# Low halves of the probabilities in steps 1 to 12: from two engines to GpSimd alone

## The chip, the cores and the metric

The kernel runs on all eight cores of one Trainium2 chip, two of the sixteen batches on each, with the weights repeated. Each core has five engines with queues of their own: PE (TensorE, matmuls), DVE (VectorE), ACT (ScalarE), POOL (GpSimd) and SP (SyncE, which issues most transfers). They meet only at semaphores, which the program sets by hand. The time of a run is that of the slowest core, in device microseconds; shown is the median of several runs.

## The reference, cut to what matters

```python
def _L0_xattn_ref(x, context, ...):            # 16 heads of 64, one k and v for all heads
    xn, cn = layer_norm(x, ln_g, ln_b), layer_norm(context, cln_g, cln_b)
    q = (xn @ Wq).reshape(b, n, HEADS, DIM_HEAD).transpose(0, 2, 1, 3) * scale
    k, v = split(cn @ Wkv)                      # 1601 keys
    attn = jax.nn.softmax(jnp.einsum('bhid,bjd->bhij', q, k), axis=-1)
    out = jnp.einsum('bhij,bjd->bhid', attn, v)
    out = out.transpose(0, 2, 1, 3).reshape(b, n, INNER) @ Wo
    ff = xn @ Wff1
    h, gate = ff[..., :FF_INNER], ff[..., FF_INNER:]
    return out + jax.nn.silu(gate) * h @ Wff2

x = x + jnp.tanh(g_xattn[0]) * _L0_xattn_ref(_layernorm(x), ctx_1024, ...)   # x: 16 x 256 x 128
x = x + jnp.tanh(g_ffn[0]) * _L0_ffn_ref(_layernorm(x), ...)                 # 8 experts, the best 2 weighed
```

Everything is float32. The attention of 256 tokens and 16 heads over 1601 keys is nearly all of the work that concerns the change.

## The kernel before

**Rounds and steps.** A core handles its two batches in eight rounds, four for each batch; a round has four heads, so 4 x 256 = 1024 query columns (`GC`), and goes over the 1601 keys in 13 steps of 128 keys (`KT`; the last step has 65). That makes 104 steps (`NS`), numbered through. Steps 0 to 12 are the first round.

**A step.** PE makes the scores of 128 keys by 1024 queries in two halves of 512 columns (L1375, L1376), two steps ahead of their use. ACT takes the exponential of each half twice: once rounded to float16 into `PH` (L562, L573) and once in float32 into `P32` (L569, L577); each adds one to `exp_done`, so four in a step. The low half of the probabilities is `PL = P32 - PH` in float16. PE then weighs the values with them in eight groups of 128 queries, each of three matmuls: high times high, high times low, low times high (L1399, L1401, L1403). With these splits float16 matmuls give float32-like results.

**Who makes PL.** DVE subtracts columns 0 to 383 (`LOWD`, L1022) as soon as the first half of P32 is there (`exp_done` two in the step), and adds one to `lo_dve`. GpSimd subtracts columns 384 to 1023 (640 of them, L759) when all four exponentials are done, and adds one to `lo_rest`. In the last 13 steps (`ALONE`) DVE does all of it. PE waits for `lo_dve` before the first group of a step and for `lo_rest` before the fourth. ACT waits for both, two steps back, before it writes the first P32 of a step, since P32 has two buffers; before the second P32 it waits for `lo_rest` again.

**Work beside it.** A planner places side jobs in the steps, in `JOBS[s]`. Most are `max`: one matmul (L1287) that gives the scores of 128 queries against 400 keys of a later round, read by a DVE maximum (L977); their three PSUM banks go round, so PE can't start a side job before the one three back has been read. Steps 0 to 2 have three maxima each; step 3 one output matmul of the gated branch (`ff2`, L1291); steps 4 and 5 four maxima; step 6 one and a query projection (`q`); step 7 the other `ff2`; steps 8 to 11 four; step 12 two. PE does up to two of them between the first scores and the weighing of a step and the rest behind it.

**Other work of the first round.** DVE takes the statistics of the second batch's context in four parts behind the maxima of steps 0 to 3 (L878, called in `beside`). GpSimd waits for the last of these at the head of its step 4 and makes the second moments from them in steps 4 to 9 (L701 to L723), one part ahead of each L759; in step 7 it waits for a first guess of the root that DVE makes at the end of its step 6 (L883, L886). In every second step from step 10 on it normalises two tiles of that context (L732, L734). Before step 0 GpSimd issues the two transfers of the experts' weights, 2 MB each (L693, L694).

**DVE's order** in the loop over s: the low part of step s+1 (L1022), the first maximum, side jobs of step s-1 that are no maxima, the other maxima, at the end of a round the division by the sums (L1045, L1050), then `beside(s)`. Every queue is written out by hand; nothing is reordered.

Of the kernel before, what the change touches and what calls it, by code (L numbers as in the profile page):

```python
# [17 lines left out]
ALU = mybir.AluOpType  # L18
# [23 lines left out]
KT = -(-J // P)  # L42
# [11 lines left out]
NS = R * KT  # L54
# [8 lines left out]
PRING = 4  # L63
SRING = 3
JRING = 3
LOWD = 384
LAG = 2
ALONE = NS - KT
SPLIT_AT = NS - KT - 4
LIFT = 22.0  # L70
MAX_END = 8
# [98 lines left out]
def build(nc, x, ctx_in, ln, gates_in, Wq, Wkv, Wo, Wff1, Wff2, router_wT, w1, w2, out):  # L170
    stack = ExitStack()
    with stack:
# [3 lines left out]
        def sem(name):  # L176
            return stack.enter_context(nc.semaphore(name))
# [37 lines left out]
        P32 = sb("P32", [P, 2, GC])  # L215
        PH = sb("PH", [P, PRING, GC], F16)
        PL = sb("PL", [P, PRING, GC], F16)
# [35 lines left out]
        with nc.sbuf_tensor("w1_raw", [P, E, FF], F32) as w1_raw, nc.sbuf_tensor("w2_raw", [P, E, FF], F32) as w2_raw:  # L253
# [32 lines left out]

        job_mm = sem("job_mm")
        bank_free = [sem(f"bank_free_{i}") for i in range(JRING)]
        scores_done, exp_done, lo_dve, lo_rest, pv_done, o_evac = (
            sem(n) for n in ("scores_done", "exp_done", "lo_dve", "lo_rest", "pv_done", "o_evac"))  # L290

        rw_split, w_hi_done, pick_made, pick_ready, w_split = (
            sem(n) for n in ("rw_split", "w_hi_done", "pick_made", "pick_ready", "w_split"))
# [5 lines left out]


        EXPS = 4

        def half_bank(s, u):

            return PS[:, (2 * s + u) % SRING, :]
# [68 lines left out]
        with nc.Block() as block:  # L374
# [62 lines left out]
            def _(act):  # L437
# [117 lines left out]
                def exps(s, half):  # L555

                    kp = keys_of(s % KT)
                    if half == 0:
                        act.wait_ge(scores_done, 2 * s + 1)
                        if s >= PRING:  # L560
                            act.wait_ge(pv_done, s - PRING + 1)
                        nc.scalar.activation(PH[0:kp, s % PRING, 0:CH], half_bank(s, 0)[0:kp, :], ACT.Exp,  # L562
                                             scale=SCALE).then_inc(exp_done, 1)
                        if s == 1:
                            act.wait_ge(ff_hid, NB)
                        elif s >= 2:
                            act.wait_ge(lo_dve, s - 1)
                            act.wait_ge(lo_rest, s - 1)
                        nc.scalar.activation(P32[0:kp, s % 2, 0:CH], half_bank(s, 0)[0:kp, :], ACT.Exp,  # L569
                                             scale=SCALE).then_inc(exp_done, 1)  # L570
                    else:
                        act.wait_ge(scores_done, 2 * s + 2)
                        nc.scalar.activation(PH[0:kp, s % PRING, CH:GC], half_bank(s, 1)[0:kp, :], ACT.Exp,  # L573
                                             scale=SCALE).then_inc(exp_done, 1)
                        if s >= 2:
                            act.wait_ge(lo_rest, s - 1)
                        nc.scalar.activation(P32[0:kp, s % 2, CH:GC], half_bank(s, 1)[0:kp, :], ACT.Exp,  # L577
                                             scale=SCALE).then_inc(exp_done, 1)

                def gelus(q, half):  # L580
                    if half == 0:
                        act.wait_ge(h_mm, 2 * q + 1)
                        if q >= 2:
                            act.wait_ge(y_mm, q - 1)
                        nc.scalar.activation(hid_hi[:, q % 2, 0, :], half_bank(NS + q, 0), ACT.Gelu).then_inc(gelu_done, 1)
                        if q >= 2:
                            act.wait_ge(h_lo_first, q - 1)
                        else:
                            act.wait_ge(lo_dve, NS - 1 + q)
                            act.wait_ge(lo_rest, NS - 1 + q)  # L590
                        nc.scalar.activation(P32[:, q % 2, 0:CH], half_bank(NS + q, 0), ACT.Gelu).then_inc(gelu_done, 1)  # L591
                    else:
                        act.wait_ge(h_mm, 2 * q + 2)
                        nc.scalar.activation(hid_hi[:, q % 2, 1, :], half_bank(NS + q, 1), ACT.Gelu).then_inc(gelu_done, 1)
                        if q >= 2:
                            act.wait_ge(h_lo_second, q - 1)
                        else:
                            act.wait_ge(lo_rest, NS - 1 + q)
                        nc.scalar.activation(P32[:, q % 2, CH:GC], half_bank(NS + q, 1), ACT.Gelu).then_inc(gelu_done, 1)
# [14 lines left out]
                for s in range(NS + 1):  # L614
                    for half in range(2):
# [4 lines left out]
                        for job, n in JOBS[s - 1] if s and half == 0 else []:  # L620
                            evacuate(job, n)
                        if half == 0 and (s - SPLIT_AT) % 2 and SPLIT_AT <= s < SPLIT_AT + 2 * E:
                            round_expert(s - SPLIT_AT)

# [37 lines left out]
            def _(pool):  # L662
# [91 lines left out]
                def low_probabilities(s):  # L754
                    kp = keys_of(s % KT)
                    if s >= ALONE:
                        return
                    pool.wait_ge(exp_done, EXPS * s + EXPS)
                    nc.gpsimd.tensor_tensor(PL[0:kp, s % PRING, LOWD:GC], P32[0:kp, s % 2, LOWD:GC],  # L759
                                            PH[0:kp, s % PRING, LOWD:GC], ALU.subtract).then_inc(lo_rest, 1)  # L760
# [11 lines left out]
            def _(dve):  # L772
# [245 lines left out]
                def low_probabilities(s):  # L1018
                    kp = keys_of(s % KT)
                    width = LOWD if s < ALONE else CH  # L1020
                    dve.wait_ge(exp_done, EXPS * s + 2)
                    dve.tensor_tensor(PL[0:kp, s % PRING, 0:width], P32[0:kp, s % 2, 0:width],  # L1022
# [48 lines left out]
                def beside(s):  # L1071
# [5 lines left out]
                    if s in (27, 28):  # L1077
# [3 lines left out]
                        dve.tensor_copy(pick[:, half, :], pick32[s - 27]).then_inc(pick_ready, 1)  # L1081
                    if SPLIT_AT <= s < SPLIT_AT + 2 * E:
                        split_experts(s - SPLIT_AT)
                    for b in range(B):
# [17 lines left out]
                for job, n in FIRST[2:]:  # L1102
                    evacuate(job, n)
                for s in range(NS):
                    if s + 1 < NS:
                        low_probabilities(s + 1)
                    else:
                        low_hidden(0)
                    maxes = [x for x in JOBS[s] if x[0][0] == "max"]
                    before = [x for x in (JOBS[s - 1] if s else []) if x[0][0] != "max"]  # L1110
                    last = s % KT == KT - 1
                    first = min(2, len(maxes)) if last else len(maxes)
                    for job, n in maxes[:1] + before + maxes[1:first]:
                        evacuate(job, n)
                    if last:
                        divide(s // KT)
                    for job, n in maxes[first:]:
                        evacuate(job, n)
                    beside(s)
                    if ALONE <= s + 1 < NS:  # L1120
                        low_rest(s + 1)
                    if s == NS - 1:
                        low_second(0)
# [56 lines left out]
            def _(pe):  # L1180
# [197 lines left out]
                def weigh(s, half):  # L1378
                    r, kt = divmod(s, KT)
                    b, kp = r // G, keys_of(kt)  # L1380
                    if kt == 0:
                        if r:
                            pe.wait_ge(o_evac, 2 * (r - 1) + half + 1)
                        else:
                            pe.wait_ge(v_lo, 2)
                        if half == 0 and r == G:
                            for u in range(2):
                                here = AT[("v", u)][1]
                                pe.wait_ge(job_bank(here)[1], here // JRING + 1)
                    if half == 0:  # L1390
                        pe.wait_ge(lo_dve, s + 1)
                    for k in range(4):
                        if half == 0 and k == LOWD // P:

                            pe.wait_ge(lo_rest, s + 1)
                        q = slice((4 * half + k) * P, (4 * half + k + 1) * P)
                        o0 = k * (DH + 1)
                        hi, lo = PH[0:kp, s % PRING, q], PL[0:kp, s % PRING, q]
                        pe.matmul(O[:, half, o0:o0 + DH + 1], hi, VH[0:kp, b, kt, :],  # L1399
                                  start=(kt == 0 and k == 0), stop=False, skip_group_check=True)  # L1400
                        pe.matmul(O[:, half, o0:o0 + DH], hi, VL[0:kp, b, kt, :],  # L1401
                                  start=False, stop=False, skip_group_check=True)
                        mm = pe.matmul(O[:, half, o0:o0 + DH + 1], lo, VH[0:kp, b, kt, :],  # L1403
                                       start=False, stop=(kt == KT - 1), skip_group_check=True)
                    if half == 1:
                        mm.then_inc(pv_done, 1)
# [144 lines left out]
```

## Time and profile before

| | us |
|---|---|
| median of three runs | 401.31 (399.82 to 402.02) |
| the profiled execution | 401.93 |
| span of its slowest core, core 1 | 400.2 |
| spans of all cores | 394.0 to 400.2 |
| PE busy (share of the span) | 346.1 (86%) |
| DVE busy | 318.3 (80%) |
| ACT busy | 300.7 (75%) |
| GpSimd busy | 169.2 (42%) |

The busy times are averages over stages that differ: GpSimd has nothing to do in the last quarter and is at five tenths or more in much of the first half. The timelines below count microseconds from the first instruction of their core, and give for an instruction its start and its duration.

### The profile page before, as it was taken

The numbers are of one execution on the slowest core, as the hardware profiler recorded it, in microseconds if no ns is written. First come the engines' busy times: TensorE is split into PE (matmuls) and PEld (weight loads), VectorE is DVE, ScalarE is ACT, GpSimd is POOL, SyncE is SP. The second block draws the span as 40 slices with busy tenths as digits, with TensorE's granted clock in tenths as the row PEclk, the third lists the DMA queues.
The fourth block names the chain that finished last, engine by engine and source line by source line (L and its number), as shares of the span: only waits on it lengthen the run. The fifth ranks groups of instructions, "written<-read, shape, count | busy, mean of one in ns | idle before, by whom it ended". The sixth has DMA issues, their size and how long they took to land.

```text
span 400.2 us, 9637 instructions; the slowest of 8 cores (394.0 to 400.2 us)
## 1 busy us (share of the span) xinstructions
PE 346.1 (86%) x3802; PEld 275.0 (69%) x3802; DVE 318.3 (80%) x673; ACT 300.7 (75%) x582; POOL 169.2 (42%) x151
## 2 busy tenths in 40 slices
PE   0489796889989899899999999999868789989995
PEld 0355475668877667687788778778646567978894
DVE  2889794678879788987896798797999888686675
ACT  1475764667898799698978879889779889758782
POOL 3206634586877545564674556555541000000000
PEclk9999998989999999999999999999998999999999
DMA  6433292100010002000000100100000000000000
GB/s 156 144 69 108 34 316 74 29 3 0 3 27 2 2 12 60 3 2 14 16 2 2 29 1 2 28 2 2 2 3 2 2 2 2 0 2 0 15 2 14
DMA packets 6585, 11.86 MB, mean 30 GB/s; under 512 B 1290, under 2 KB 4108, under 8 KB 6540
## 3 DMA queue, kind: packets, MB, share of 16 engines
q1 hardware_dynamic: 5196, 6.98, 7.1%
q0 software_dynamic: 1056, 4.19, 3.7%
q8 instruction: 30, 0.49, 0.5%
q14 instruction: 15, 0.12, 0.1%
q10 hardware_dynamic: 288, 0.07, 0.1%
HBM read 8.00 MB, written 0.26 MB: 21 GB/s over the span
## 4 chain that ended last, share of the span: by engine, by line
PE 53%; DVE 17%; ACT 9%; issue 6%; POOL 5%; DVEq 3%; POOLq 3%; DMA 2%; SPq 1%; ACTq 0%
PE PS L1375 8%; PE PS L1287 7%; PE PS L1376 7%; PE PS L1442 5%; PE PS L1399 4%; PE PS L1424 4%; POOL PL L759 4%; DVE PL L1022 4%; PE PS L1403 4%; PE PS L1401 4%; DVE cm L977 3%; DMA ctx_sb<-ctx_dram 2%; PE PS L1241 2%; PE PS L1319 2%; ACT P L577 2%
## 5 line engine op out<-in xcount | busy, mean ns | idle before, releaser
L759 POOL TENSOR_TENSOR PL<-P,PH 128x640 f16<-128x640 f32 (+1 forms) x91 | 133.6, 1469 | 94.3 <-ACT P L577 90.4
L977 DVE TENSOR_REDUCE cm<-PS 128x1 f32<-128x400 f32 x224 | 118.9, 568 | 24.2 <-PE PS L1287 22.7
L1399 PE MATMUL PS<-VH,PH 128*128 128x65 f16 (+1 forms) x832 | 90.8, 197 | 15.6 <-POOL PL L759 7.6
L1399 PEld LDWEIGHTS PS<-VH,PH 128*128 128x128 f16 (+1 forms) x832 | 75.4, 98 | 38.5 <-issue 14.3
L1375 PE MATMUL PS<-QH,K 128*128 128x512 f32 (+1 forms) x208 | 97.6, 469 | 4.0 <-ACT P L577 2.7
L1401 PE MATMUL PS<-VL,PH 128*128 128x64 f16 (+1 forms) x832 | 89.7, 195 | 0.0
L1403 PE MATMUL PS<-VH,PL 128*128 128x65 f16 (+1 forms) x832 | 89.4, 195 | 0.0
L1022 DVE TENSOR_TENSOR PL<-P,PH 128x384 f16<-128x384 f32 (+2 forms) x104 | 73.6, 707 | 15.1 <-ACT P L569 14.6
L1376 PE MATMUL PS<-QL,K 128*128 128x512 f32 (+1 forms) x208 | 83.2, 400 | 0.0
L573 ACT ACTIVATE PH<-PS 128x512 f16<-128x512 f32 (+1 forms) x104 | 63.0, 605 | 22.1 <-PE PS L1376 21.4
L1403 PEld LDWEIGHTS PS<-VH,PL 128*128 128x128 f16 (+1 forms) x832 | 77.4, 99 | 0.0
L1401 PEld LDWEIGHTS PS<-VL,PH 128*128 128x128 f16 (+1 forms) x832 | 77.4, 99 | 0.0
L1287 PE MATMUL PS<-K,QH 128*128 128x400 f32 x224 | 69.4, 366 | 8.8 <-DVE cm L977 7.7
L562 ACT ACTIVATE PH<-PS 128x512 f16<-128x512 f32 (+1 forms) x104 | 64.0, 616 | 10.8 <-PE PS L1376 10.8
L569 ACT ACTIVATE P<-PS 128x512 f32<-128x512 f32 (+1 forms) x104 | 65.0, 625 | 5.3 <-POOL PL L759 3.5
L577 ACT ACTIVATE P<-PS 128x512 f32<-128x512 f32 (+1 forms) x104 | 63.1, 607 | 0.0
L1287 PEld LDWEIGHTS PS<-K,QH 128*128 128x128 f32 x224 | 43.0, 192 | 27.9 <-DVE cm L977 16.0
L1375 PEld LDWEIGHTS PS<-QH,K 128*128 128x128 f32 (+1 forms) x208 | 39.3, 189 | 11.8 <-ACT P L577 5.2
L1376 PEld LDWEIGHTS PS<-QL,K 128*128 128x128 f32 (+1 forms) x208 | 39.6, 190 | 2.1 <-issue 0.7
L1442 PE MATMUL PS<-QH,w_hi 128*128 128x256 f32 x64 | 19.0, 297 | 2.6 <-DVE QL L1033 2.1
L1424 PE MATMUL PS<-z_hi,w_hi 128*128 128x256 f32 x64 | 19.0, 296 | 0.6 <-ACT P L591 0.4
L1191 PE MATMUL PS<-ident,ctx_sb 128*128 128x128 f32 x26 | 5.0, 325 | 15.7 <-DVE ctx_sb L840 15.7
(198 smaller groups left out, 533.5 us busy)
## 6 DMA issues: line engine op xcount, KB each, us to landing
w_raw<-w_dram POOLq DMA_DIRECT2D x2, 2048.0 KB, 16.5
QH<-QH SPq DMA_DIRECT2D x8, 256.0 KB, 2.9
K<-K SPq DMA_DIRECT2D x2, 416.0 KB, 3.9
ctx_sb<-ctx_dram SPq DMA_DIRECT2D x3, 256.0 KB, 6.1
ctx_sb<-ctx_dram SPq DMA_DIRECT2D x1, 768.0 KB, 6.0
wq_sb<-Wq_dram SPq DMA_DIRECT2D x1, 512.0 KB, 8.5
w_raw<-Wff_dram SPq DMA_DIRECT2D x1, 512.0 KB, 8.7
wo_sb<-Wo_dram SPq DMA_DIRECT2D x1, 512.0 KB, 10.3
```

What stands on the lines that cost most here:

```text
L562: nc.scalar.activation(PH[0:kp, s % PRING, 0:CH], half_bank(s, 0)[0:kp, :], ACT.Exp, scale=SCALE).then_inc(exp_done, 1)
L569: nc.scalar.activation(P32[0:kp, s % 2, 0:CH], half_bank(s, 0)[0:kp, :], ACT.Exp, scale=SCALE).then_inc(exp_done, 1)
L577: nc.scalar.activation(P32[0:kp, s % 2, CH:GC], half_bank(s, 1)[0:kp, :], ACT.Exp, scale=SCALE).then_inc(exp_done, 1)
L759: nc.gpsimd.tensor_tensor(PL[0:kp, s % PRING, LOWD:GC], P32[0:kp, s % 2, LOWD:GC], PH[0:kp, s % PRING, LOWD:GC], ALU.subtract).then_inc(lo ...
L977: dve.tensor_reduce(cm[:, m // MC, m % MC:m % MC + 1], bank[:, 0:MCHUNKS[m % MC][1]], AX.X, ALU.max).then_inc(free, 1)
L1022: dve.tensor_tensor(PL[0:kp, s % PRING, 0:width], P32[0:kp, s % 2, 0:width], PH[0:kp, s % PRING, 0:width], ALU.subtract).then_inc(lo_dve, 1)
L1287: mm = pe.matmul(bank[:, 0:w], QH[:, col:col + P], K1[r // G][:, c0:c0 + w], start=True, stop=True)
L1375: pe.matmul(bank, K1[b][:, ks], QH[:, c0:c0 + CH], start=True, stop=False)
L1376: pe.matmul(bank, K2[b][:, ks], QL[:, c0:c0 + CH], start=False, stop=True).then_inc(scores_done, 1)
L1399: pe.matmul(O[:, half, o0:o0 + DH + 1], hi, VH[0:kp, b, kt, :], start=(kt == 0 and k == 0), stop=False, skip_group_check=True)
L1401: pe.matmul(O[:, half, o0:o0 + DH], hi, VL[0:kp, b, kt, :], start=False, stop=False, skip_group_check=True)
L1403: mm = pe.matmul(O[:, half, o0:o0 + DH + 1], lo, VH[0:kp, b, kt, :], start=False, stop=(kt == KT - 1), skip_group_check=True)
```

## The change

A new constant names the steps in which GpSimd makes the whole low part: steps 1 to 12. In these GpSimd waits for the first two exponentials, subtracts columns 0 to 383 and adds one to a new semaphore, `lo_pool`; then it does its 640 columns as before. DVE leaves these steps out. PE and ACT wait, through a new function, for `lo_pool` where the step is one of the twelve and for `lo_dve` elsewhere, whose count is lower by the steps left out. On GpSimd the new instruction stands behind the moments or normalising of its step.

```diff
+POOL_ONLY = range(1, KT)
...
+        def await_low_first(engine, s):
+
+            if s in POOL_ONLY:
+                engine.wait_ge(lo_pool, s - POOL_ONLY[0] + 1)
+            else:
+                engine.wait_ge(lo_dve, s + 1 - len([k for k in POOL_ONLY if k < s]))
...
# ACT, before the first P32 of a step (and likewise before that of the first two experts)
-                            act.wait_ge(lo_dve, s - 1)
+                            await_low_first(act, s - 2)
                             act.wait_ge(lo_rest, s - 1)
...
# GpSimd, low_probabilities(s)
                     if s >= ALONE:
                         return
+                    if s in POOL_ONLY:
+                        pool.wait_ge(exp_done, EXPS * s + 2)
+                        nc.gpsimd.tensor_tensor(PL[0:kp, s % PRING, 0:LOWD], P32[0:kp, s % 2, 0:LOWD],
+                                                PH[0:kp, s % PRING, 0:LOWD], ALU.subtract).then_inc(lo_pool, 1)
                     pool.wait_ge(exp_done, EXPS * s + EXPS)
                     nc.gpsimd.tensor_tensor(PL[0:kp, s % PRING, LOWD:GC], P32[0:kp, s % 2, LOWD:GC],
                                             PH[0:kp, s % PRING, LOWD:GC], ALU.subtract).then_inc(lo_rest, 1)
...
# DVE, loop over s
-                    if s + 1 < NS:
+                    if s + 1 < NS and s + 1 not in POOL_ONLY:
                         low_probabilities(s + 1)
-                    else:
+                    elif s + 1 == NS:
                         low_hidden(0)
...
# PE, weigh(s, half)
                     if half == 0:
-                        pe.wait_ge(lo_dve, s + 1)
+                        await_low_first(pe, s)
```

## Rows read from the trace of the kernel before

**Rows 1.** Cores: span and mean granted clock.
```profile
core 1: 400.2 us, clock 0.985
core 5: 394.0 us, clock 0.993
```
**Rows 2.** Stretch 44 to 90, core 5: busy us (instructions) per engine, PEclk, DMA, GB/s.
```profile
44.00:90.00 46.00, 40.71 (x436) 30.80 (x434) 37.30 (x82) 31.86 (x64) 29.96 (x42) 1.00 0.35 97
```
**Rows 3.** Timeline, DVE, core 5: start, us, instruction, xcount [idle before, releaser].
```profile
49.43 0.55 DVE L1022 TENSOR_TENSOR PL<-P,PH 128x384 f16<-128x384 f32 x1
...
52.30 1.53 DVE L1022 TENSOR_TENSOR PL<-P,PH 128x384 f16<-128x384 f32 x1
...
55.21 0.85 DVE L878 BATCH_NORM_STATS2 stats<-ctx_sb 128x6 f32<-128x128 f32 x4
...
84.33 1.32 DVE L1022 TENSOR_TENSOR PL<-P,PH 65x384 f16<-65x384 f32 x1
...
89.63 0.19 DVE L1045 RECIPROCAL rden<-PS 128x8 f32<-128x8 f32 x1
```
**Rows 4.** Timeline, PE, core 5.
```profile
52.95 0.35 PE L1287 MATMUL PS<-K,QH 128*128 128x402 f32 x1
...
54.37 0.93 PE L1287 MATMUL PS<-K,QH 128*128 128x400 f32 x2 [0.62 <-DVE cm L977]
...
62.09 0.20 PE L1399 MATMUL PS<-VH,PH 128*128 128x65 f16 x1 [0.71 <-POOL PL L759]
```
**Rows 5.** Timeline, GpSimd, core 5.
```profile
52.01 1.41 POOL L759 TENSOR_TENSOR PL<-P,PH 128x640 f16<-128x640 f32 x1 [3.66 <-ACT P L577]
...
59.48 0.46 POOL L701 TENSOR_TENSOR kmean<-stats 128x13 f32<-128x13 f32 x1 [3.77 <-DVE stats L878]
...
60.63 1.40 POOL L759 TENSOR_TENSOR PL<-P,PH 128x640 f16<-128x640 f32 x1 [0.33 <-issue]
...
62.91 1.41 POOL L759 TENSOR_TENSOR PL<-P,PH 128x640 f16<-128x640 f32 x1
...
65.81 1.41 POOL L759 TENSOR_TENSOR PL<-P,PH 128x640 f16<-128x640 f32 x1 [0.31 <-issue]
68.53 0.45 POOL L717 TENSOR_TENSOR kwork<-kroot 128x13 f32<-128x13 f32 x1 [1.31 <-DVE kroot L886]
...
72.73 0.58 POOL L723 TENSOR_TENSOR kroot<-kroot,kwork 128x13 f32<-128x13 f32 x1
73.45 1.40 POOL L759 TENSOR_TENSOR PL<-P,PH 128x640 f16<-128x640 f32 x1
...
78.99 3.07 POOL L759 TENSOR_TENSOR PL<-P,PH 128x640 f16<-128x640 f32 x2
...
83.83 1.40 POOL L759 TENSOR_TENSOR PL<-P,PH 65x640 f16<-65x640 f32 x1
```
**Rows 6.** Timelines, GpSimd and (last row) DVE, core 1.
```profile
41.47 1.27 POOL L684 TENSOR_TENSOR OT<-P,O_sb 128x512 f32<-128x512 f32 x1 [2.35 <-ACT O_sb L504]
...
61.91 0.46 POOL L701 TENSOR_TENSOR kmean<-stats 128x13 f32<-128x13 f32 x1 [3.79 <-DVE stats L878]
...
65.44 1.39 POOL L759 TENSOR_TENSOR PL<-P,PH 128x640 f16<-128x640 f32 x1 [2.71 <-ACT PH L562]
...
74.73 0.45 POOL L717 TENSOR_TENSOR kwork<-kroot 128x13 f32<-128x13 f32 x1 [2.78 <-DVE kroot L886]
...
83.66 0.62 POOL L732 TENSOR_TENSOR ctx_sb<-ctx_sb,kmean 128x256 f32<-128x256 f32 x1
...
96.60 0.20 DVE L1045 RECIPROCAL rden<-PS 128x8 f32<-128x8 f32 x1
```
**Rows 7.** Stretches of core 1 (61 to 74) and core 5 (59 to 60), columns as above.
```profile
61.00:62.00 1.00, 1.00 (x6) 0.90 (x5) 1.00 (x4) 0.12 (x1) 0.09 (x1) 1.00 0.94 266
62.00:74.00 12.00, 8.91 (x97) 7.35 (x96) 5.61 (x12) 6.49 (x13) 6.31 (x12) 0.86 0.06 16
...
59.00:60.00 1.00, 1.00 (x7) 0.89 (x5) 0.86 (x3) 0.00 (x0) 0.52 (x2) 1.00 0.04 12
```

More of the change, by code:

```diff
@@ L288, in build @@
         bank_free = [sem(f"bank_free_{i}") for i in range(JRING)]
-        scores_done, exp_done, lo_dve, lo_rest, pv_done, o_evac = (
-            sem(n) for n in ("scores_done", "exp_done", "lo_dve", "lo_rest", "pv_done", "o_evac"))
+        scores_done, exp_done, lo_dve, lo_pool, lo_rest, pv_done, o_evac = (
+            sem(n) for n in ("scores_done", "exp_done", "lo_dve", "lo_pool", "lo_rest", "pv_done", "o_evac"))
         rw_split, w_hi_done, pick_made, pick_ready, w_split = (
@@ L588, in gelus @@
                         else:
-                            act.wait_ge(lo_dve, NS - 1 + q)
+                            await_low_first(act, NS - 2 + q)
                             act.wait_ge(lo_rest, NS - 1 + q)
```

## The prediction, made blind

> **What bounds the kernel now.** I read the cores first: the slowest, core 1, spans 400.2 us and the quickest, core 5, 394.0 [rows 1]. The profiled execution took 401.93 us, 1.73 more than its longest span, and lies 0.62 above the median of 401.31. The change touches only the first round, so I then read that round engine by engine on core 5, where nothing disturbs it, and held core 1 beside it. On core 5 from 44 to 90 us DVE is busy 37.3 us, PE 40.7, ACT 31.9 and GpSimd 30.0 of 46 [rows 2]: no engine is full, the bound moves between them. Three stretches are to be seen.
>
> First, steps 0 to 3. DVE reads chunk maxima back to back, and PE waits for it: the pair of max matmuls at 54.37 waited 0.62 us for L977 [rows 4]. One of DVE's low subtractions, at 52.30, takes 1.53 us where its neighbour at 49.43 takes 0.55 [rows 3]. GpSimd's L759 of 52.01 ran until 53.42 [rows 5], and 53.42 plus some 0.4 is where the DVE one ends: it stood behind GpSimd.
>
> Second, steps 4 to 9. Here GpSimd is already the tight one. It holds L759 and the small L701 to L723 operations, its starts are 2.28 and 2.90 us apart with nothing but its own work between (60.63, 62.91, 65.81) [rows 5], and PE waits for it at 62.09 [rows 4].
>
> Third, steps 10 to 12. DVE has four maxima and a slow subtraction in a step (1.32 us at 84.33), and the round closes at L1045 at 89.63 [rows 3], while GpSimd started its last L759 at 83.83, ended it at 85.2 [rows 5] and has over 3 us to spare.
>
> What is lost in this round stays lost: core 1 reaches L1045 6.97 us after core 5 (96.60 against 89.63) [rows 3, 6], and its span is 6.2 us longer [rows 1]. So I count the change at L1045 of round 0 and carry it to the end.
>
> **What is removed.** Twelve L1022 of steps 1 to 12 leave DVE, ten or so at 0.55 and two or three at 1.2 to 1.5 us [rows 3], 8.9 us of DVE at most. Only part lies on the path. Step 1: the next maximum read is bound by its matmul anyhow; nothing. Step 2: without the 1.53 us DVE reads two maxima at once and the third when its matmul of 52.95 is through, so at 53.85 and not at 55.2, where L878 follows them [rows 3, 4]: 1.4 us for DVE. PE waited only 0.62 there, so PE gains 0.6 to 0.8. Then DVE still runs two times 0.78 of L878, three maxima of 1.5 together (those from 53.8 to 55.2) and one more L878 before it releases L701; without the subtractions of steps 3 and 4 (0.46 of DVE time each) that release comes at 57.5 where it came at 59.4, so 1.9 us sooner. Steps 5 to 12: the subtraction is hidden behind GpSimd's chain up to step 9, and from step 10 its removal takes 1.2 us out of every 3.1 us step of DVE. It stops being the bound there, and GpSimd is late next.
>
> **What is added.** Twelve subtractions of 128x384 on GpSimd. No row has this size. From 640 elements 1.40 us [rows 5]; 512 elements of fp32 take 1.27 and 256 of fp32 0.61 [rows 6]. Between the last two a line gives 0.94, by the element 640 gives 0.84. I take 0.90. The ends for the range are the two neighbouring sizes: 0.61 and 1.27. Each is preceded by a wait for ACT's second exponential of the step, which is met a microsecond before the wait for the fourth, so it costs nothing where GpSimd is behind; queued behind it on GpSimd are that step's L759 and, after it, the moments and L732 and L734. PE's weighing and ACT's exponential two steps on wait for the new one. No DMA is issued there. In step 4 the order matters: L701 to L703 stand before the new subtraction, so the low part of step 4, which DVE made without waiting for the statistics, now waits for them.
>
> The Trainium skill's GPSIMD Engine Reference (Elementwise, side-by-side cycle accounting) gives about 2.6 cycles for an element of a two-input operation, at 1.2 GHz, and advises DVE for elementwise work; an estimate from that page is 0.83 us for 384 elements, and the sum below would be 0.8 us less. The trace agrees as far as it goes: 1.40 us for 640 elements.
>
> **The sum on core 5.** Steps 1 to 3 have room for 0.90 on GpSimd (it stands idle over 3 us before the second). Released at 57.5, L701 starts at 57.6; its distance to L759 was 1.15 us (59.48 to 60.63), plus 0.90: the L759 of step 4 starts at 59.65, 1.0 sooner than before. From there GpSimd's own work counts, all from [rows 5]: 2.28 to step 5, 2.90 to step 6, 1.41 for that L759 (the 1.31 us that follow were a wait for DVE's L886, whose operands come no later now), 68.53 to 73.45 is 4.92 for steps 7 and 8, less 0.37 for the L723 that stood behind DVE's subtraction; 78.99 less 73.45 is 5.54 for steps 9 and 10; 1.36 for step 11; 1.36 and 1.33 for L759, L732 and L734 up to step 12. That is 20.7. Eight additions of 0.90 make 7.2. So the L759 of step 12 starts at 87.5 and ends at 88.95. PE's last five of eight groups (0.09 us each) and the wake-up put L1045 at 89.5; before 89.63: -0.1. GpSimd loses 3.7 us here and has them to spare. After that ACT's exponentials of steps 13 and 14 are some 1 us later, and DVE, whose pace counts in round 1, doesn't wait for them.
>
> **The same on core 1**, which sets the time. There L759 of step 4 stood idle 2.71 us until 65.44 although its inputs were there [rows 6]. If that holds, it is followed by the same 7.2 us of additions, of which the waits that GpSimd had on this core (for L886, and for ACT before step 12) take up nearly all: the L1045 comes at about 96.3 against 96.60. I take -0.2 for the execution: 401.7 against 401.93, and for the median **401.1 us**. With 0.61 and 1.27 for the addition, the sum moves by 8 times -0.29 and +0.37: 398.8 to 404.1.
>
> **Rivals.** (1) GpSimd becomes the bound and nothing ahead pays for it: slower. The place is L701 in step 4. On core 1 the DMA engines were busy 0.94 with the weights in the microsecond in which L701 began, and the next L759 hung until 65.44; on core 5 they were at 0.04 when L701 ran, and it didn't hang [rows 6, 7]. The change moves L701 1.9 us ahead, into the weights' transfer, on more cores, and puts the first half of step 4 behind it too. Then step 4 starts no sooner: L759 on core 1 at 66.3, plus 20.7 and 7.2 and half of the 2.78 us for which it waited for L886 in step 7 on this core [rows 6], ends at 97.1, L1045 at 97.7: +1.1. PE then stands for over 4 us, and core 1 shows what follows: a granted clock of 0.86 of the full 2.4 GHz over the next 12 us [rows 7], which is 1.7 us. Together +2.8: 404.1. It decides from the point at which L701 starts before the weights have landed on the slowest core. Against it: only DVE's release is sure to move, the transfer may.
>
> (2) DVE's relief pays more than I count: faster. If the addition costs 0.61 to 0.75, or the slow subtractions (1.2 to 1.5 us behind GpSimd) bound PE more than seen, GpSimd's chain ends over 2 us sooner: -3, 398.3. Against it: the rows show GpSimd bound by its own work from step 4 on.
>
> The Trainium skill's SBUF — State Buffer (Who interferes with whom) says that a DVE instruction with two SBUF inputs and a GpSimd instruction that reads SBUF exclude each other for the whole instruction. By that rule twelve such encounters vanish, which is this rival. The trace agrees that single ones take 1.53 instead of 0.55.
>
> (3) The change does nothing visible, as L1022 is hidden: this gives the same time as the forecast, and isn't counted apart.
>
> **Chances.** Forecast 0.55, (1) 0.32, (2) 0.13. The range must reach both rivals and the bounds of the size: 398.6 to 405.0. A measurement can tell about 0.5%, or 2 us, from no change. Faster by over that 0.13, within it 0.55, slower 0.32.
>
> **What would show it.** Twelve GpSimd instructions of 128x384 near 0.90 us, none of 1.2 or more on DVE in steps 1 to 12; L701 1.9 us sooner counted from the first L759; GpSimd without idle time from step 4 to step 12; DVE's idle time before its maxima up; L1045 within 1 us of before on an undisturbed core. The prediction is wrong if the addition costs over 1.1 us, if L759 or the new instruction hangs in step 4 on most cores, or if L1045 moves by over 2 us with GpSimd idle, which would mean that another engine carries the chain.

## The result and the profile after

The change made the kernel slower. Four executions of the changed kernel have a median of 405.56 us (405.40 to 406.39), four of the kernel before, on the same chip, 401.07 us. The ratio is 1.0118, with a 95% interval of 1.0086 to 1.0150: some 4.5 us more. The forecast was 401.1, the range's upper end 405.0. In some executions of any of these kernels the cores of one half of the chip run at a lower clock and the time is several per cent longer; the ratios here and below leave those out.

The page of the profiled execution (405.54 us), its head and the costliest groups that the change touches. L759 has become L771, the new subtraction is L768, and of the other lines that are named L562 to L717 are 8 lines lower and those from L878 on 12.

```profile
span 403.8 us, 9637 instructions; the slowest of 8 cores (396.5 to 403.8 us)
PE 348.5 (86%) x3802; PEld 277.3 (69%) x3802; DVE 310.5 (77%) x661; ACT 301.0 (75%) x582; POOL 177.6 (44%) x163
...
L771 POOL TENSOR_TENSOR PL<-P,PH 128x640 f16<-128x640 f32 (+1 forms) x91 | 132.4, 1456 | 86.5 <-ACT P L585 86.1
...
L1411 PE MATMUL PS<-VH,PH 128*128 128x65 f16 (+1 forms) x832 | 91.9, 198 | 18.8 <-POOL PL L768 5.9
...
L1034 DVE TENSOR_TENSOR PL<-P,PH 128x384 f16<-128x384 f32 (+2 forms) x92 | 67.4, 733 | 14.1 <-ACT P L577 13.6
```

DVE is busy 7.8 us less and GpSimd 8.4 us more than on the page before, as intended; the time went the other way. The new entry is the one at L1411: PE waited 5.9 us for L768. The view of the cores says where to look, since the order of the cores has changed:

```profile
core 0: 396.8 us, clock 1.000
core 1: 402.0 us, clock 0.992
...
core 4: 396.5 us, clock 0.996
core 5: 403.8 us, clock 0.979
```

Core 5, the quickest before [rows 1], is the slowest now. Its GpSimd in the stretch of [rows 5], as a timeline (start, duration, instruction, idle time before it in brackets):

```profile
55.58 1.41 POOL L771 TENSOR_TENSOR PL<-P,PH 128x640 f16<-128x640 f32 x1
58.51 0.22 POOL L709 TENSOR_TENSOR kmean<-stats 128x13 f32<-128x13 f32 x1 [1.52 <-DVE stats L890]
...
58.88 0.22 POOL L711 TENSOR_TENSOR kvar<-stats 128x13 f32<-128x13 f32 x1
65.08 0.91 POOL L768 TENSOR_TENSOR PL<-P,PH 128x384 f16<-128x384 f32 x1 [5.98 <-issue]
65.94 1.40 POOL L771 TENSOR_TENSOR PL<-P,PH 128x640 f16<-128x640 f32 x1
```

The first three moments of step 4 are done at 59.1, and then GpSimd does nothing for 5.98 us, although P32 of the step is ready (its second half ends at 57.8 on ACT). "issue" says that the profile shows no instruction that it waited for. The other engines then wait. The rows below are of PE, of DVE and of the windows (62 to 74, the columns of [rows 2]), all of core 5:

```profile
66.04 0.20 PE L1411 MATMUL PS<-VH,PH 128*128 128x65 f16 x1 [4.88 <-POOL PL L768]
```
```profile
69.78 1.06 DVE L989 TENSOR_REDUCE cm<-PS 128x1 f32<-128x400 f32 x2 [7.70 <-PE PS L1299]
...
99.57 0.19 DVE L1057 RECIPROCAL rden<-PS 128x8 f32<-128x8 f32 x1
```
```profile
62.00:74.00 12.00, 7.24 (x62) 6.22 (x63) 2.42 (x6) 3.40 (x7) 8.16 (x12) 0.72 0.03 10
```

PE stands 4.88 us, DVE 7.70, and ACT is busy 3.40 of the 12 us. The mean clock granted in this stretch is 0.72 of the full 2.4 GHz, so part of it ran at the lower level of 1.2. The divide that ends the round comes at 99.57.

The same hang stands in step 4 of all eight cores: 2.36, 4.05, 2.41, 2.35, 2.10, 5.98, 3.22 and 2.56 us on cores 0 to 7. Before there were two: 2.71 on core 1 [rows 6] and 2.76 on core 4; on the other six the same distance is 0.33. To take out how the cores differ ahead of the round, I use from here on the **offset**: the divide (L1045, now L1057) less the start of the first L759 of step 0 on that core. Over the eight cores its mean was 46.93 before (45.19 to 49.76) and is 50.11 after (47.99 to 53.84).

### The profile page after: what moved, and what is told of

It reads as the page before. It is cut to its first block, busy times and chain, and to the rows that moved or that the text cites. A ratio compares the mean times of both kernels' runs of the same rounds, so it can differ in the third digit from the quotient of the medians.

```text
span 403.8 us, 9637 instructions; the slowest of 8 cores (396.5 to 403.8 us)
## 1 busy us (share of the span) xinstructions
PE 348.5 (86%) x3802; PEld 277.3 (69%) x3802; DVE 310.5 (77%) x661; ACT 301.0 (75%) x582; POOL 177.6 (44%) x163
## 3 DMA queue, kind: packets, MB, share of 16 engines
q0 software_dynamic: 1056, 4.19, 3.9%
## 4 chain that ended last, share of the span: by engine, by line
PE 52%; DVE 15%; ACT 10%; issue 7%; POOL 5%; POOLq 4%; DMA 3%; DVEq 3%; SPq 1%; ACTq 0%
PE PS L1387 8%; PE PS L1299 7%; PE PS L1388 6%; PE PS L1454 5%; PE PS L1411 4%; PE PS L1436 4%; PE PS L1415 3%; PE PS L1413 3%; POOL PL L771 3%; DVE PL L1034 3%; DVE cm L989 3%; PE PS L1253 2%; ACT P L585 2%; DMA ctx_sb<-ctx_dram 2%; PE PS L1331 2%
## 5 line engine op out<-in xcount | busy, mean ns | idle before, releaser
L771 POOL TENSOR_TENSOR PL<-P,PH 128x640 f16<-128x640 f32 (+1 forms) x91 | 132.4, 1456 | 86.5 <-ACT P L585 86.1
L1411 PE MATMUL PS<-VH,PH 128*128 128x65 f16 (+1 forms) x832 | 91.9, 198 | 18.8 <-POOL PL L768 5.9
L1411 PEld LDWEIGHTS PS<-VH,PH 128*128 128x128 f16 (+1 forms) x832 | 76.0, 99 | 41.8 <-issue 14.7
L1413 PE MATMUL PS<-VL,PH 128*128 128x64 f16 (+1 forms) x832 | 90.8, 195 | 0.0
L1415 PE MATMUL PS<-VH,PL 128*128 128x65 f16 (+1 forms) x832 | 90.6, 196 | 0.0
L581 ACT ACTIVATE PH<-PS 128x512 f16<-128x512 f32 (+1 forms) x104 | 63.0, 606 | 24.1 <-PE PS L1388 23.3
L1034 DVE TENSOR_TENSOR PL<-P,PH 128x384 f16<-128x384 f32 (+2 forms) x92 | 67.4, 733 | 14.1 <-ACT P L577 13.6
L1436 PE MATMUL PS<-z_hi,w_lo 128*128 128x256 f32 x64 | 18.0, 282 | 0.0
```

The source lines that it names most:

```text
L1413: pe.matmul(O[:, half, o0:o0 + DH], hi, VL[0:kp, b, kt, :], start=False, stop=False, skip_group_check=True)
```

## The experiments

Theory A: the loss is the hang. The code has `pool.drain()` between the moments, to make one safe for the next. I read this drain as waiting not for GpSimd's arithmetic alone but also for the two transfers of the experts' weights, which GpSimd itself issued ahead of step 0; the first drain behind them is that of step 4. Where DVE frees the moments before the weights have landed, GpSimd is held. What speaks for it in the traces of before and after: on the ten cores that hang, the next instruction starts 0.75 to 0.95 us after the last stretch of 0.05 us with a packet of the weights in it, and on the others the weights were through. Rival B: the loss is the work itself, twelve times 0.91 us on an engine that was already the tight one in steps 4 to 9. Rival C: memory traffic or its port holds GpSimd's reads or writes while the weights land, and no wait of the program does. In the expectations, which were recorded before each run, A is called theory D and B theory P; theory F there is that GpSimd waits for its own code behind the weights or, in experiment 4, C.

### 1. The changed kernel with counted waits in place of the drains

```diff
+ made = [0]
+ def counted(ins): ins.then_inc(moment_done, 1); made[0] += 1
+ def fence(): pool.wait_ge(moment_done, made[0])
- nc.gpsimd.tensor_tensor(kmean[:, :], stats[:, 0:KT, 1], stats[:, 0:KT, 4], ALU.add)
+ counted(nc.gpsimd.tensor_tensor(kmean[:, :], stats[:, 0:KT, 1], stats[:, 0:KT, 4], ALU.add))
...
- pool.drain()
+ fence()
```

The moment instructions add one each to a semaphore of their own, and each drain among them becomes a wait for the count so far (one of them waits on `k1var_ready`, which its instruction signals anyhow). The drains ahead of step 0 and around the normalising stay.

> The changed kernel, with each drain in the second moments (steps 4 to 9 of GpSimd) replaced by a count on a semaphore and a wait for it. Theory D (the first drain on GpSimd behind its own two weight transfers waits until these have landed): the instruction after L711 in step 4 follows within 0.6 us on every core, where 2.1 to 6.0 us lay between them; the slowest core loses 2.4 to 6 us of hang and what TensorE's low clock made of it, and the time comes to 399 to 402 us. Theory F (GpSimd waits for its own code behind the weights, whatever stands there): the gap stays at 2 to 6 us, 405 us. Theory P (the additions on GpSimd alone make the loss): the gap goes, but the time stays at 404 to 405.

Measured: 400.01 us, ratio to before 0.9996 [0.9971, 1.0022]. The whole loss is gone. The timeline of GpSimd on core 0 of this kernel (the moments are L719 to L721 here, the subtractions L778 and L781), and the windows of the same core:

```profile
57.28 0.23 POOL L719 TENSOR_TENSOR kmean<-stats 128x13 f32<-128x13 f32 x1 [1.52 <-DVE stats L900]
57.46 0.23 POOL L720 TENSOR_TENSOR kwork<-stats 128x13 f32<-128x13 f32 x1
57.65 0.22 POOL L721 TENSOR_TENSOR kvar<-stats 128x13 f32<-128x13 f32 x1
57.95 0.91 POOL L778 TENSOR_TENSOR PL<-P,PH 128x384 f16<-128x384 f32 x1
58.82 1.41 POOL L781 TENSOR_TENSOR PL<-P,PH 128x640 f16<-128x640 f32 x1
```
```profile
57.00:58.00 1.00, 1.00 (x6) 0.88 (x5) 0.20 (x2) 0.54 (x2) 0.64 (x4) 1.00 1.02 283
58.00:59.00 1.00, 1.00 (x7) 0.87 (x6) 0.00 (x0) 0.00 (x0) 1.00 (x2) 1.00 0.32 102
```

L778 starts at 57.95 while the DMA engines are fully busy (1.02), and takes its usual 0.91 us. So the memory traffic doesn't hold GpSimd, which speaks against C; and B alone can't be what cost 4.5 us, as all twelve subtractions are still here. No core hangs: on all eight, L778 follows the end of L721 by 0.08 us, with the weights still on their way. That ends theory F as well, since the same instructions follow the same transfers.

### 2. The kernel before with the same counted waits

The edit is that of experiment 1, made in the kernel before.

> The kernel before with the same replacement of the drains. Theory D: the gap of 2.7 us that two of eight cores showed is gone on all, the slowest core gains up to 3 us: 398.5 to 400.5 us. Theory F: gap on some cores as before, 401. Against e1_after_fence it shows what the twelve moved subtractions cost without the hang: theory D expects the two within 1 us, theory P 3 to 4 us more for the changed one.

Measured: 399.85 us, ratio 0.9982 [0.9949, 1.0015], and no hang. Against it, experiment 1 is the change alone with the hang out of both: 0.14 of a percent, or some 0.6 us, within the intervals nothing. The mean offset says the same: 45.56 in experiment 1, 45.01 here, +0.55. The forecast had -0.1 for core 5. Against before, the counted waits take 1.92 us off the mean offset, but the time doesn't follow: what the two hangs of before cost it can't be told from nothing.

### 3. The kernel before with one drain more, at the head of step 2

```diff
+ if s == 2:
+     pool.drain()
```

This asks the drain alone, at a place where GpSimd has nothing unfinished of its own but the weights.

> The kernel before with one more drain on GpSimd at the head of step 2, some 50 us into the run, while the weights are on their way and long before the statistics. Theory D: GpSimd stands there until about 0.7 us after the last packet of the weights, at 60 to 65 us, the subtraction of step 2 starts 8 to 12 us later than before, all cores lose 6 to 10 us (407 to 411), and no gap is left in step 4. Theory F: a drain with nothing before it costs under 0.3 us, and the time stays at 401.

Measured: 407.2 us, ratio 1.0183 [1.0111, 1.0255]; it rests on two executions, so its size is rough. GpSimd and the windows of core 4:

```profile
43.54 1.20 POOL L693 DMA_DIRECT2D w_raw<-w_dram  x1 [1.19 <-DVE QL L1096]
44.76 1.70 POOL L694 DMA_DIRECT2D w_raw<-w_dram  x1
...
48.97 1.40 POOL L759 TENSOR_TENSOR PL<-P,PH 128x640 f16<-128x640 f32 x1 [1.08 <-ACT P L577]
63.21 2.75 POOL L759 TENSOR_TENSOR PL<-P,PH 128x640 f16<-128x640 f32 x2 [12.85 <-issue]
69.14 0.46 POOL L701 TENSOR_TENSOR kmean<-stats 128x13 f32<-128x13 f32 x1 [3.18 <-DVE stats L880]
...
70.11 1.41 POOL L759 TENSOR_TENSOR PL<-P,PH 128x640 f16<-128x640 f32 x1
```
```profile
50.00:62.00 12.00, 8.01 (x77) 6.33 (x76) 8.42 (x23) 4.73 (x9) 0.36 (x1) 0.80 0.97 311
62.00:63.00 1.00, 0.00 (x0) 0.00 (x0) 0.00 (x0) 0.00 (x0) 0.00 (x0) 0.50 0.07 21
```

The L759 of step 1 ends at 50.4, and the next starts at 63.21, 12.85 us later, when the DMA share has fallen from 0.97 to 0.07. The drains of step 4 on the same core, the weights being in, cost nothing visible: L703 at 69.75 is followed at 70.11 by L759. This shows where the wait is: the first drain behind GpSimd's own transfers waits until they have landed, also at another place.

### 4. The weights issued by SyncE instead of GpSimd, all else as after

```diff
  sp.wait_ge(shift_in, 64)
+ sp.dma_start(w1_raw[:, :, :], w1.rearrange("e p f -> p e f")).then_inc(experts_in[0], 16)
...
- nc.gpsimd.dma_start(w1_raw[:, :, :], w1.rearrange("e p f -> p e f")).then_inc(experts_in[0], 16)
```

The drains stay, and so do the bytes; what goes is that the engine that drains is the one that issued them. The second transfer is moved likewise.

> The whole change with its drains, but the two weight transfers issued by SyncE behind the second batch's context instead of by GpSimd. Theory D (a drain on GpSimd waits for what GpSimd's own queue has in flight): no gap in step 4 on any core although the same bytes are under way in the same stretch; GpSimd's first L759 may also come up to 2.9 us sooner, since the two issues no longer stand before it. Time within 2 us of the kernel before, 398 to 402. A theory by which the traffic itself holds GpSimd up (theory F): the gap stays, 404 to 406.

Measured: 399.79 us, ratio 0.9986 [0.9962, 1.0010], no hang on any core. Core 7, GpSimd and the windows:

```profile
60.02 0.22 POOL L711 TENSOR_TENSOR kvar<-stats 128x13 f32<-128x13 f32 x1
60.38 0.91 POOL L768 TENSOR_TENSOR PL<-P,PH 128x384 f16<-128x384 f32 x1
```
```profile
59.00:60.00 1.00, 1.00 (x11) 0.87 (x8) 0.57 (x3) 0.92 (x2) 0.35 (x2) 1.00 0.90 268
60.00:61.00 1.00, 1.00 (x6) 0.88 (x5) 0.00 (x0) 0.00 (x0) 0.86 (x3) 1.00 0.32 98
61.00:62.00 1.00, 1.00 (x7) 0.82 (x5) 0.00 (x0) 0.49 (x2) 1.00 (x2) 1.00 0.11 29
```

With the weights still arriving (share 0.90, 0.32, 0.11), the drain between L711 and L768 is passed within 0.14 us. On the other seven cores it is passed within 0.15 us too. What was held was the drain behind GpSimd's own transfers. Together with 1 and 3 this settles A against C. One thing isn't told apart: with the issuer the kind of queue changes too (the page of after has 4.19 MB on q0, `software_dynamic`; here they are on q1, `hardware_dynamic`), so the wait may belong to GpSimd as issuer or to what that queue asks of it.

### 5. Only the additions of steps 4 to 12, and only those of steps 1 to 3

```diff
- POOL_ONLY = range(1, KT)
+ POOL_ONLY = range(4, KT)
```

That is the first kernel, with the drains kept; in the steps left out DVE makes the low part as before.

> The changed kernel with GpSimd alone in steps 4 to 12 only; DVE keeps steps 1 to 3, so the statistics are released only some 0.5 us sooner than before. Theory D: as L701 starts near where it did, only the cores whose weights land late hang, but the eight added subtractions and the first half of step 4 behind the moments find no gain ahead of them: 402 to 404.5. Theory P: all of the loss, 405. If the loss came from steps 1 to 3 alone, 401.

Measured: 403.86 us, ratio 1.0110 [1.0079, 1.0142]. The second kernel has `range(1, 4)`.

> The changed kernel with GpSimd alone in steps 1 to 3 only, drains kept. Theory D: the statistics come some 1.5 to 2 us sooner than before, so GpSimd reaches its drain while the weights are on their way on nearly all cores and hangs until 0.7 us after them; the subtraction of step 4 is DVE's again and L759 of steps 5 to 12 has no additions before it, so only the hang is paid: 400 to 403 us. If the additions were all of the loss: 398 to 400.

Measured: 400.05 us, ratio 0.9990 [0.9962, 1.0017]. The two halves of the change differ. GpSimd on core 0 of the first, then on core 1 of the second:

```profile
62.49 0.22 POOL L711 TENSOR_TENSOR kvar<-stats 128x13 f32<-128x13 f32 x1
63.48 0.92 POOL L768 TENSOR_TENSOR PL<-P,PH 128x384 f16<-128x384 f32 x1 [0.78 <-issue]
```
```profile
60.94 0.21 POOL L711 TENSOR_TENSOR kvar<-stats 128x13 f32<-128x13 f32 x1
63.95 1.39 POOL L771 TENSOR_TENSOR PL<-P,PH 128x640 f16<-128x640 f32 x1 [2.80 <-ACT PH L570]
```

With steps 4 to 12 alone the moments come late, on core 0 at 62.1, and meet little of the transfer: the gaps are 0.33 to 1.42 us on seven cores and 2.81 on one. Their mean is 0.93, and it was 0.93 before too. So the loss of 1.1% is here not more hang but the added work (mean offset 49.83 against 46.93 before), and rival B is right of this half. With steps 1 to 3 alone DVE frees the moments earlier, and five of eight cores hang 2.45 to 3.12 us (mean offset 47.30): what the relief gives, the drain takes. The time alone doesn't decide this one, as 400.05 lies between what the two theories expected; the gaps and experiment 6 do.

### 6. Steps 1 to 3 alone, with the counted waits

The edits of experiments 1 and 5 (second kernel) together.

> Steps 1 to 3 on GpSimd alone and the drains of the moments replaced by counted waits. Theory D: the relief of DVE in steps 1 to 3 is no longer eaten by the hang and no addition follows in the stretch in which GpSimd is tight: step 4 starts 2 us sooner than in the kernel before, the division of round 0 comes at 43 to 44 us after the first L759 where e2_before_fence has 44.3 to 44.8, and the time is 1 to 2.5 us under the kernel before. If nothing of the relief is kept, it equals e2_before_fence.

Measured: 396.24 us, ratio 0.9893 [0.9864, 0.9921]: 4.2 us under the kernel before, more than the 1 to 2.5 expected, and faster than both kernels of the case. Mean offset 43.39, against 45.01 with the counted waits alone. The view of its cores, and GpSimd on core 1:

```profile
core 0: 393.7 us, clock 0.989
core 1: 391.0 us, clock 0.994
...
core 6: 395.7 us, clock 0.978
```
```profile
58.24 0.46 POOL L719 TENSOR_TENSOR kmean<-stats 128x13 f32<-128x13 f32 x1 [1.99 <-DVE stats L900]
...
59.14 1.40 POOL L781 TENSOR_TENSOR PL<-P,PH 128x640 f16<-128x640 f32 x1
```

L781 of step 4 follows L719 by 0.90 us, where L759 followed L701 by 1.15 on an unheld core before [rows 5].

### 7. Steps 1 to 3 and 10 to 12, with the counted waits

```diff
- POOL_ONLY = range(1, KT)
+ POOL_ONLY = (1, 2, 3, 10, 11, 12)
```

> Counted waits in the moments, and GpSimd alone in steps 1 to 3 and 10 to 12, where DVE is the bound, while DVE keeps steps 4 to 9, where GpSimd is. Theory (each engine is relieved where it is tight): the division of round 0 comes 41.5 to 43 us after the first L759, and the time is 2 to 4 us under the kernel before. Rival: in steps 10 to 12 PE and ACT follow GpSimd once it has the whole low part, and it equals e6_after_1to3_fence within 0.5 us.

Measured: 396.25 us, ratio 0.9898 [0.9872, 0.9923]: the same as experiment 6 to 0.01 us. The expectation's theory missed on the divide (mean offset 44.05, where it had 41.5 to 43, and 43.39 in experiment 6), and its rival came true. In steps 10 to 12 GpSimd has room for the subtraction, as the third stretch of the prediction had it, but DVE's relief there gives nothing more. Experiment 1 differs from this one only in steps 4 to 9, and is 1.0% slower: it is there that the added work costs.

## Why the prediction was wrong

The ratios put side by side, each against the kernel before in the same rounds, give the account:

| | drains | counted waits |
|---|---|---|
| nothing moved | 1 | 0.9982 |
| steps 1 to 3 | 0.9990 | 0.9893 |
| steps 1 to 3 and 10 to 12 | not run | 0.9898 |
| steps 4 to 12 | 1.0110 | not run |
| steps 1 to 12 | 1.0118 | 0.9996 |

With counted waits, steps 1 to 3 give 0.9% (3.6 us) and steps 4 to 12 then take 1.0% (4.1 us): the forecast's "no change" is a sum of this form, with a smaller relief in it (1.9 us). With the drains steps 4 to 12 take nearly the same, 1.1%, but steps 1 to 3 give 0.1%. The loss of the change is the price of the added work, which the relief ahead of it was to pay and, behind the drain, didn't.

By the steps of the prediction:

- **The added subtraction, 0.90 us: right.** It took 0.91 on core 5, 0.92 at the start of step 5 on core 0. The bounds of 0.61 and 1.27 were wider than needed. By the 0.83 us that the prediction estimated from the Trainium skill's GPSIMD Engine Reference (Elementwise — side-by-side cycle accounting), the eight additions of its sum would be 0.56 us less, not 0.8.
- **DVE's release of L701 1.9 us sooner: right, a little small.** From the first L759 to L701 core 5 took 15.04 us before, and takes 12.78 now, 2.26 less. The slow subtraction of 1.53 us [rows 3] is gone, and DVE runs maxima and statistics back to back.
- **"Released at 57.5, L701 starts at 57.6; its distance to L759 was 1.15 us ... plus 0.90": this is the step that failed, and the one that cost the time.** It gives 2.05 us. Measured, L709 to L771 is 3.82 us on core 0 and 7.43 on core 5. The 1.15 us was read from a core whose weights had landed when L701 ran (DMA share 0.04 [rows 7]); the forecast moved the instruction ahead of their landing and carried the distance along. A hang in step 4 on most cores was one of the signs that the prediction named for being wrong. The rest of this step stands once the drain is gone: 1.54 us in experiment 1 (57.28 to 58.82).
- **From step 4 to step 12, 20.7 plus 7.2 us: right.** On core 0, which has the highest clock, the L771 of steps 4 and 12 start 27.62 us apart, against 27.9. On core 5, behind the longest hang, it is 28.99.
- **"PE's last five of eight groups ... and the wake-up put L1045 at 89.5": a second step that failed.** It gives 2.0 us from the start of step 12's L759 to the divide. Measured are 4.07 or 4.08 on seven cores and 4.64 on core 5, with the hang or without it (4.07 on average in experiments 1 and 4, where no core hangs). On core 0 PE's weighing of step 12 ends at 91.9, as forecast; DVE comes to the divide two microseconds later:

```profile
90.40 2.61 DVE L1034 TENSOR_TENSOR PL<-P,PH 128x384 f16<-128x384 f32 x1
...
93.90 0.19 DVE L1057 RECIPROCAL rden<-PS 128x8 f32<-128x8 f32 x1
```

This L1034 is DVE's own subtraction of step 13, which stands ahead of the divide in its queue. GpSimd, late now, runs the L771 of steps 12 and 13 without a gap, from 89.83 to 92.60, and L1034 ends 0.4 behind them, as the one at 52.30 did in the prediction's own reading. Before, the two L759 were 1.69 us apart and L1022 took 1.23 us there. The prediction took the slow subtractions of steps 1 to 12 away and left out the one of step 13. That L1034 stands behind GpSimd is read from these times; no run takes it out.
- **The divide: missed by both.** The forecast had -0.1 on core 5 and -0.3 on core 1. The mean offset rose by 3.18 us; on core 5 by 8.65. With the drains kept and no hang (experiment 4) it is 46.92, as before, and so is the time; so it is the hang that made the kernel slower than before, and the late divide may have used up what else would have been gained. In experiment 1 six of eight cores have an offset of 45.15 to 45.5, which is what the forecast gave for core 5 (45.1), but by luck: without the drains step 12 is reached some 2 us sooner than forecast (85.61 less 44.48 is 41.1 on core 0, forecast 43.1), and the divide takes 2.07 longer from there.
- **Rival (1) is what happened**, by its mechanism (L701 starts before the weights are in, and what follows in step 4 hangs), though it didn't say what makes GpSimd wait. Its size was too small: it gave 404.1, measured are 405.56. Its price took core 1's hang, ending at 66.3, and a clock of 0.86 over 12 us, 1.7 us; together +2.8. The hang on the core that sets the time of the profiled execution was twice as long (5.98 against 2.71), the clock behind it 0.72, and against core 1 of before the offset is 4.08 us longer (53.84 against 49.76), the span 3.6. The forecast's working, 12 x 0.28 = 3.4 us, overstates what the clock took in this round: from step 4 to the divide core 5 lost 1.9 us to core 0 (28.99 and 4.64 against 27.62 and 4.07). The range reached 405.0 to take this rival in and was 0.56 short.
- **The chances.** The condition of rival (1) was stated: L701 ahead of the landing on the slowest core. Against it the prediction put that the transfer might move as well. It doesn't: it is issued before step 0, nothing of the change lies ahead of it, and its last packets are no sooner (at 61.4 us on average before, 62.3 after). The last packets start at 59.5 to 62.25 us on the six unheld cores before, and a release some two microseconds ahead of 59.5 to 62 reaches into that on most. Read on all eight cores, the rows spoke for (1).
- **Rival (2)**, more relief than counted, is wrong of the whole and right of a part: experiment 6 lies at 0.9893. Its first condition didn't hold (the subtraction isn't cheaper than 0.75). Its second ground, DVE's slow subtractions, may hold in steps 1 to 3, where DVE stands ahead of the statistics; no run separates it from the rest of the relief.

What stays open: the mean offset of experiment 6 is 1.6 us under that of experiment 2, and its time 3.6 us. The rest was gained outside the stretch that the offset measures, or is the spread between executions; that wasn't tried, and the two traces can't tell, since that of experiment 2 is of its quickest execution (396.76 us) and that of experiment 6 of its slowest (397.47). Each mean offset is of one execution, and offset and time don't go together throughout: before and experiment 2 differ by 1.92 us in the one and by nothing measurable in the other. Nor was steps 4 to 12 run with counted waits.

## What to carry to other kernels

A duration or a distance read from the trace holds for the place where it was read: before it is carried to an earlier time, look at what was in flight there, on every core and not on the undisturbed one alone. A drain on an engine that also issues transfers can be a wait for those; where it is meant to order arithmetic, a semaphore counted by that arithmetic does it without, or another engine can issue the transfer. And a move of work pays step by step: here it paid in the three steps in which the giver is tight and the taker has room, cost as much in steps 4 to 9, and did neither in steps 10 to 12. Where an engine gets later by the move, look also at the first instruction behind the change that overlaps with it: here that was DVE's subtraction of step 13.

## What the runs showed of the hardware

I had not expected that an explicit drain on GpSimd waits for transfers that GpSimd issued. It held for 2.1 to 6.0 us in the kernel after and for 12.85 us on core 4 of experiment 3, ended 0.75 to 0.95 us after the last packets of the weights there (up to 1.4 on the cores of experiment 5), and wasn't there with the same bytes issued by SyncE. The profile gives such a wait no releaser of its own: on core 5 it says "issue", on core 0 it names L581 of ACT, which had just made an exponential of step 5, while what L768 needs of step 4 had been done since 56.4:

```profile
61.34 0.91 POOL L768 TENSOR_TENSOR PL<-P,PH 128x384 f16<-128x384 f32 x1 [2.36 <-ACT PH L581]
```

A counted wait is also a little cheaper than a drain with nothing in flight: L719 to L778 takes 0.67 us in experiment 1, L709 to L768 0.73 in experiment 4 with the same instructions between. GpSimd's subtraction of 384 elements at 0.91 us lies 0.08 over the 0.83 that the forecast estimated from the Trainium skill's GPSIMD Engine Reference (Elementwise — side-by-side cycle accounting). For 640 elements the 2.6 cycles of that page give 1.39 us, an estimate too, and the trace agrees with 1.40 to 1.41; at 384 the measured 0.91 decides.

DVE's subtraction of 384 elements took 0.55 us by itself, 1.18 to 1.53 beside one of GpSimd's on core 5 of before, and 2.53 to 2.64 on all eight cores of the kernel after where two of GpSimd's ran without a gap. So the engines meet at more than the semaphores of the program.
